# Three-expert adapter with layer norm: four buffers for the rescaled tile, a new order of each engine's head

## The diff under test

`normed` gets DEEP (4) buffers in place of PAR (2), and ScalarE's rescale waits for the shift of four tiles back in place of two. The tail of the sort (the table of store addresses) goes from VectorE to GpSimd, which was waiting at that point. GpSimd does the roots of tiles 0 to 2, with the sums of tiles 4 to 6, before its first shift. VectorE takes the low half of the third slot of wu from GpSimd, and copies the last bias row earlier; its first low half of wu moves behind the second `down_bias`, and both first scalings of tiles 2 and 3 come together later. ScalarE copies the upper bias rows before its first cast of x. TensorE's tiles 1 and 2 multiply the low half of g before the low half of wu. Two weight and x loads change places.

```diff
@@ -56,7 +56,7 @@
     EARLY = 3
-    WARM_UPS = 9, 4, 4, 2
+    WARM_UPS = 10, 4, 3, 2
     with ExitStack() as ctx:
         def sb(name, shape, dt=F32):
...
@@ -138,7 +139,7 @@
         var_eps = sb("var_eps", [P, DEEP])
         rstd = sb("rstd", [P, DEEP])
         scaled = sb("scaled", [P, DEEP, H])
-        normed = sb("normed", [P, PAR, H])
+        normed = sb("normed", [P, DEEP, H])
         res = sb("res", [P, FAR, H])
@@ -149,7 +150,7 @@
         y_ps = [ps(f"y_ps{i}", [P, H]) for i in range(YBANKS)]
         key_ps = hg_ps[1]
-        bd_banks = [y_ps[E][:], hg_ps[0][:, 0:E * BN - H]]
+        bd_banks = [y_ps[E][:], hg_ps[1][:, H - BN:H]]
         itok_in = sem("itok_in")
         wd_in = [sem(f"wd_in{e}") for e in range(E)]
...
@@ -305,10 +308,10 @@
             load_w_up(sp, 0, from_expert[0])
             load(2, 2, entries(2, 0, 2))
             load_w_up(sp, 1, from_expert[1])
-            for t in range(3, 5):
+            load(3, 3, entries(3, 0, 2))
+            load_w_up(sp, 2, from_expert[2])
+            for t in range(4, 6):
                 load(t, t, entries(t, 0, 2))
-            load_w_up(sp, 2, from_expert[2])
-            load(5, 5, entries(5, 0, 2))
             sp.dma_start(lnw_rows[:], rows_of(ln_w, P)).then_inc(lnw_in, 16)
             load(6, 6, entries(6, 0, 2))
             sp.dma_start(lnb_rows[:], rows_of(ln_b, P)).then_inc(lnb_in, 16)
@@ -353,7 +356,20 @@
             pool.wait_ge(const_ready, 6)
             pool.tensor_copy(pick[:], ident[:, 0:B_ROWS].unsqueeze(2).broadcast_to([P, B_ROWS, P])).then_inc(
                 pick_ready, 1)
-            pool.wait_ge(slots_ready, 2)
+
+            def mark(ins, steps):
+
+                ins.then_inc(marking, 1)
+                pool.wait_ge(marking, steps)
+
+            pool.wait_ge(rows_ready, 2)
+            pool.tensor_copy(slot_batch_f[:], slot_batch[:]).then_inc(marking, 1)
+            mark(pool.tensor_tensor(slot_step[:], key_f[:, 1:1 + SLOTS], key_f[:, 0:SLOTS], ALU.subtract), 2)
+            mark(pool.tensor_scalar(slot_same[:], slot_step[:], 0.0, float(B), ALU.is_equal, ALU.mult), 3)
+            mark(pool.tensor_tensor(slot_step[:], slot_same[:], slot_batch_f[:], ALU.add), 4)
+            mark(pool.tensor_copy(slot_store[:], slot_step[:]), 5)
+            pool.tensor_copy(io_table[:].rearrange("p (t n) -> p t n", n=3)[:, STORE_A_LAG:, 2],
+                             slot_store[:, 0:SLOTS:2]).then_inc(slots_ready, 1)
             def add_bias(t, c):
@@ -378,24 +394,34 @@
                 pool.wait_ge(normed_ready, t + 1)
                 if from_tile(t, FAR):
                     pool.wait_ge(stored[c % FAR], landed_count(t - FAR, c))
-                pool.tensor_tensor(res[:, c % FAR, :], normed[:, c % PAR, :], lnb_rows[:, ds(e * H, H)],
+                pool.tensor_tensor(res[:, c % FAR, :], normed[:, c % DEEP, :], lnb_rows[:, ds(e * H, H)],
                                    ALU.add).then_inc(res_ready, 1)
             pool.wait_ge(bu_last_ready, 1)
             pool.wait_ge(bu_ready, E - 1)
             for t in range(3):
                 add_bias(t, t)
-            w_up_low(pool, 1).then_inc(wu_lo_rest, 1)
+            w_up_low(pool, 1).then_inc(wu_lo_second, 1)
             add_bias(3, 3)
-            w_up_low(pool, 2).then_inc(wu_lo_rest, 1)
+
+            for t in range(3):
+                power(t, t)
+                add_bias(t + DEEP, t + DEEP)
+            shift(0, 0)
+            power(3, 3)
+            shift(1, 1)
+            add_bias(3 + DEEP, 3 + DEEP)
+            power(4, 4)
+            shift(2, 2)
+            add_bias(4 + DEEP, 4 + DEEP)
+            shift(3, 3)
             def body(t, c):
-                if exists(t - 1):
-                    shift(t - 1, c - 1)
+                shift(t - 1, c - 1)
                 power(t, c)
                 add_bias(t + DEEP, c + DEEP)
-            for t in range(FAR + 1):
+            for t in range(5, FAR + 1):
                 body(t, t)
             tiles(pool, body, FAR + 1, TILES - 1 - DEEP)
             power(LAST - 2, LAST - 2)
@@ -459,9 +485,9 @@
                 act.wait_ge(scaled_ready, t + 1)
                 act.wait_ge(rstd_ready, t + 1)
-                if from_tile(t, PAR):
-                    act.wait_ge(res_ready, t - PAR + 1)
-                act.activation(normed[:, c % PAR, :], scaled[:, c % DEEP, :], ACT.Copy,
+                if from_tile(t, DEEP):
+                    act.wait_ge(res_ready, t - DEEP + 1)
+                act.activation(normed[:, c % DEEP, :], scaled[:, c % DEEP, :], ACT.Copy,
                                scale=rstd[:, c % DEEP:c % DEEP + 1]).then_inc(normed_ready, 1)
             def wu_high(slot):
@@ -495,34 +521,34 @@
             for t in range(2):
                 load_half(act, t, 1, act.snap(head_regs[3 * t], min_val=0, max_val=B - 1))
             wd_high(2)
+            for e in range(E - 1):
+                keep_up_bias(e)
+            x_hi(0, 0)
+            x_hi(1, 1)
             for part in range(len(bd_banks)):
                 keep_down_bias(part)
-            x_hi(0, 0)
-            keep_up_bias(0)
-            x_hi(1, 1)
-            keep_up_bias(1)
+            seed(0, 0)
             wu_high(0)
             gelu(0, 0)
-            seed(0, 0)
             g_hi(0, 0)
             x_hi(2, 2)
+            gelu(1, 1)
             wu_high(1)
-            gelu(1, 1)
+            seed(1, 1)
             g_hi(1, 1)
+            gelu(2, 2)
             x_hi(3, 3)
-            seed(1, 1)
-            gelu(2, 2)
+            wu_high(2)
+            g_hi(2, 2)
+            seed(2, 2)
+
+            gelu(3, 3)
             x_hi(4, 4)
-            seed(2, 2)
-            wu_high(2)
-
-            g_hi(2, 2)
-            gelu(3, 3)
-            x_hi(5, 5)
             seed(3, 3)
             g_hi(3, 3)
             gelu(4, 4)
+            x_hi(5, 5)
             x_hi(6, 6)
             seed(4, 4)
             rescale(0, 0)
@@ -643,18 +669,16 @@
             dve.wait_ge(wd_hi_ready, 1)
             w_down_low(dve, 0).then_inc(wd_lo_ready, 1)
-            dve.tensor_copy(key_f[:], key_filled[:])
-            link(dve.tensor_scalar(slot_batch[:], key_filled[:, 1:1 + SLOTS], B - 1, None, ALU.bitwise_and))
+            dve.tensor_copy(key_f[:], key_filled[:]).then_inc(rows_ready, 1)
+            dve.tensor_scalar(slot_batch[:], key_filled[:, 1:1 + SLOTS], B - 1, None, ALU.bitwise_and).then_inc(
+                rows_ready, 1)
             dve.wait_ge(wd_hi_ready, 2)
             w_down_low(dve, 1).then_inc(wd_lo_ready, 1)
             dve.wait_ge(wd_hi_ready, 3)
             w_down_low(dve, 2).then_inc(wd_lo_ready, 1)
-            link(dve.tensor_copy(slot_batch_f[:], slot_batch[:]))
-            link(dve.tensor_tensor(slot_same[:], key_f[:, 1:1 + SLOTS], key_f[:, 0:SLOTS], ALU.is_equal))
-            link(dve.scalar_tensor_tensor(out=slot_store[:], in0=slot_same[:], scalar=float(B), in1=slot_batch_f[:],
-                                     op0=ALU.mult, op1=ALU.add))
-            dve.tensor_copy(io_view[:, STORE_A_LAG:, 2], slot_store[:, 0:SLOTS:2]).then_inc(slots_ready, 1)
+            dve.wait_ge(up_spread, E)
+            dve.tensor_copy(bu_rows[:, (E - 1) * H:E * H], y_ps[E - 1][:]).then_inc(bu_last_ready, 1)
             def x_lo(t, c):
@@ -720,29 +744,28 @@
                                          op0=ALU.mult, op1=ALU.add).then_inc(last_ready, 1)
             x_lo(0, 0)
-            dve.wait_ge(up_spread, E)
-            dve.tensor_copy(bu_rows[:, (E - 1) * H:E * H], y_ps[E - 1][:]).then_inc(bu_last_ready, 1)
             x_lo(1, 1)
             dve.wait_ge(bd_ready, len(bd_banks))
             down_bias(0, 0)
-            w_up_low(dve, 0).then_inc(wu_lo_first, 1)
+            down_bias(1, 1)
+            w_up_low(dve, 0).then_inc(wu_lo_ready, 1)
             g_lo(0, 0)
-            down_bias(1, 1)
             x_lo(2, 2)
             stats(0, 0)
-            g_lo(1, 1)
             dve.wait_ge(stats_ready, 1)
             down_bias(2, 2)
+            g_lo(1, 1)
             mean_var(0, 0)
             variance(0, 0)
             x_lo(3, 3)
             stats(1, 1)
+            dve.wait_ge(stats_ready, 2)
+            w_up_low(dve, 2).then_inc(wu_lo_ready, 1)
             g_lo(2, 2)
-            dve.wait_ge(stats_ready, 2)
+            mean_var(1, 1)
             down_bias(3, 3)
-            mean_var(1, 1)
             variance(1, 1)
             x_lo(4, 4)
             scale(0, 0)
@@ -755,7 +778,16 @@
             variance(2, 2)
             x_lo(5, 5)
             scale(1, 1)
+
+            stats(3, 3)
+            g_lo(4, 4)
+            dve.wait_ge(stats_ready, 4)
+            down_bias(5, 5)
+            mean_var(3, 3)
+            variance(3, 3)
+            x_lo(6, 6)
             scale(2, 2)
+            scale(3, 3)
             def body(t, c):
...
@@ -873,21 +904,20 @@
             def up(t, c, e):
                 w0 = e * (KB * H)
+                early = isinstance(t, int) and 0 < t < E
```

(79 more changed lines are left out.)

## The computation

```python
B, S, H = 64, 64, 512; BN = 256; E = 3
Wd, bd, Wu, bu = W_down[stream], b_down[stream], W_up[stream], b_up[stream]
g, b = ln_w[stream], ln_b[stream]
h = jnp.einsum('bsh,bhk->bsk', x, Wd) + bd[:, None, :]
h = jax.nn.gelu(h, approximate=False)
h = jnp.einsum('bsk,bkh->bsh', h, Wu) + bu[:, None, :]
h = x + h
mean = jnp.mean(h, axis=-1, keepdims=True)
var = jnp.mean(jnp.square(h - mean), axis=-1, keepdims=True)
h = (h - mean) * jax.lax.rsqrt(var + 1e-5)
return h * g[:, None, :] + b[:, None, :]
```

## The kernel as it stood

| what | before |
|---|---|
| time, median of 3 runs (lowest, highest) | 145.44 us (144.79, 146.06) |
| profiled execution: its own time, its span | 146.48 us, 144.3 us |
| busy: TensorE matmul, VectorE, ScalarE, GpSimd | 130.2, 111.7, 85.7, 106.4 us |
| 20 to 26 us: TensorE busy, granted clock | 4.79 us, 1.00 |
| 26 to 32 us | 5.51 us, 1.00 |
| 32 to 38 us | 6.00 us, 1.00 |
| 38 to 44 us | 1.90 us, 0.77 |
| 44 to 50 us | 6.00 us, 0.66 |
| 60 to 120 us | 60.00 us, 1.00 |
| 131 to 144 us (tail) | 7.12 us, 0.99 |

### Its profile

How to read it: one execution, slowest core, us unless ns; L and a number is a source line. 1 busy time by engine, 2 the same in 40 slices (tenths; PEclk the granted TensorE clock), 3 DMA queues, 4 the chain that set the end, 5 groups by cost and what they waited for, 6 DMA issues and landing times.

```text
span 144.3 us, 4085 instructions
## 1 busy us (share of the span) xinstructions
PE 130.2 (90%) x850; PEld 116.8 (81%) x851; DVE 111.7 (77%) x275; ACT 85.7 (59%) x177; POOL 106.4 (74%) x113
## 2 busy tenths in 40 slices
PE   6899896899619999999999999999999999999840
PEld 6799795789518999999999999999999899998620
DVE  1896954869427588978897988888888888888993
ACT  1675749526446466657766666666666667666710
POOL 6000696925598388889889888998898889988961
PEclk9999999999975899999999999999999999999999
DMA  2959899844214434455444555545555653332366
GB/s 53 350 164 259 286 322 319 236 145 137 57 35 133 119 103 145 145 148 148 145 145 148 145 145 148 145 145 145 147 165 148 173 130 73 77 79 45 74 168 184
DMA packets 13200, 21.94 MB, mean 152 GB/s; under 512 B 2297, under 2 KB 3842, under 8 KB 13186
## 3 DMA queue, kind: packets, MB, share of 16 engines
q1 hardware_dynamic: 8802, 15.74, 36.1%
q10 hardware_dynamic: 4384, 6.05, 15.7%
HBM read 13.39 MB, written 8.65 MB: 153 GB/s over the span
## 4 chain that ended last, share of the span: by engine, by line
PE 62%; POOL 4%; DVE 3%; issue 1%; ACT 1%; POOLq 1%; ACTq 1%; DVEq 0%
PE hg_ps L861 25%; PE y_ps L894 25%; PE xT_ps L847 7%; PE hg_ps L870 4%; POOL res L381 2%; DVE res L718 1%; POOL rstd L370 1%; POOL xb L364 1%; DVE y_ps L709 1%; POOLq L208 1%; ACT normed L464 0%; DVE r_stats L682 0%; ACTq L433 0%; DVE hb L670 0%; ACT y_ps L456 0%
## 5 line engine op out<-in xcount | busy, mean ns | idle before, releaser
L381 POOL TENSOR_TENSOR res<-normed,lnb_rows 128x512 f32<-128x512 f32 x31 | 39.9, 1287 | 18.4 <-ACT normed L464 18.3
L364 POOL TENSOR_TENSOR xb<-x_sb,bu_rows 128x512 f32<-128x512 f32 x33 | 43.7, 1326 | 12.6 <-ACT bu_rows L486 12.6
L444 ACT ACTIVATE g<-hb 128x256 f32<-128x256 f32 x33 | 13.8, 418 | 35.8 <-DVE hb L670 35.7
L894 PE MATMUL y_ps<-wu_hi,gT_hi 128*128 x66 | 23.9, 444 | 6.3 <-ACT gT_hi L449 5.1
L682 DVE BATCH_NORM_STATS2 r_stats<-y_ps 128x6 f32<-128x512 f32 x33 | 23.0, 697 | 8.2 <-issue 4.4
L861 PE MATMUL hg_ps<-wd_hi,xT_hi 128*128 x132 | 24.3, 307 | 0.0
L464 ACT ACTIVATE normed<-scaled,rstd 128x512 f32<-128x512 f32 x31 | 22.4, 724 | 2.4 <-issue 2.4
L662 DVE TENSOR_TENSOR xT_lo<-xT_ps,xT_hi 128x512 fp32r<-128x512 f32 x33 | 22.7, 689 | 1.0 <-ACT xT_hi L439 1.0
L703 DVE SCALAR_TENSOR_TENSOR scaled<-y_ps,r_mv,lnw_rows 128x512 f32<-128x512 f32 x31 | 22.9, 743 | 0.0
L894 PE MATMUL y_ps<-wu_lo,gT_hi 128*128 x66 | 21.1, 402 | 0.5 <-POOL wu_lo L258 0.5
L861 PE MATMUL hg_ps<-wd_lo,xT_hi 128*128 x132 | 21.4, 285 | 0.0
(11 more groups left out here) (87 smaller groups left out, 157.0 us busy)
## 6 DMA issues: line engine op xcount, KB each, us to landing
x_sb<-in_x_dram SPq DMA_DIRECT2D x64, 128.0 KB, 2.8
out_dram<-res ACTq DMA_DIRECT2D x33, 128.0 KB, 2.4
out_dram<-res SPq DMA_DIRECT2D x33, 128.0 KB, 2.3
wd<-in_L_cond_W_down_dram ACTq DMA_DIRECT2D x3, 512.0 KB, 4.9
wu<-in_L_cond_W_up_dram SPq DMA_DIRECT2D x3, 512.0 KB, 4.8
lnw_rows<-in_L_cond_ln_w_dram SPq DMA_DIRECT2D x1, 768.0 KB, 6.3
lnb_rows<-in_L_cond_ln_b_dram SPq DMA_DIRECT2D x1, 768.0 KB, 8.0
x_sb<-in_x_dram ACTq DMA_DIRECT2D x2, 128.0 KB, 2.8
```

Source lines behind the costliest of these rows:

```text
L364: pool.tensor_tensor(xb[:, c % DEEP, :], x_sb[:, c % FAR, :], bu_rows[:, ds(e * H, H)], ALU.add).then_inc(xb_ready, 1)
L381: pool.tensor_tensor(res[:, c % FAR, :], normed[:, c % PAR, :], lnb_rows[:, ds(e * H, H)], ALU.add).then_inc(res_ready, 1)
L894: mm = pe.matmul(y_ps[c % YBANKS][:], g_half[:, c % PAR, k * P:(k + 1) * P], w_half[:, ds(w0 + k * H, H)], start=False, stop=(n == 2 and k ...
```

## On the chip

Faster: a run takes 3.6% less time than it did.

The kernel after takes 139.77 us (139.51 to 141.14) beside 145.22 us of the kernel before on the same chip: ratio 0.9637, 95% interval [0.9559, 0.9715], so 5.45 us less, and faster beyond doubt. Its profiled execution took 139.64 us with a span of 137.6 us, against 146.48 us and 144.3 us.

A forecast was written before the change was run, and what follows sets the result against it. The prediction took TensorE to set the time, at 3.47 us per tile once running freely; 145.4 less 4.1 (stall) and 2.7 (clock) plus 0.2 (head) gave 138.8 us, between 137.2 and 141.5.

The forecast's parts named there:

- one stall before the y matmuls of tile 5: In the head, TensorE's 4.10 us wait before tile 5 was expected to go with GpSimd's new order: 4.1 us gained.
- The clock, 2.7 us expected: From 42.65 to 48.86 us a tile took 6.21 us in place of 3.47; without the idle time, 2.7 us gained.
- The four buffers: In the head, with four normed buffers ScalarE no longer waits for the shifts; no separate size given.
- The head's loss of 0.2 us: VectorE's later low half of wu delays the first y tile about 1.2 us, mostly absorbed by gaps; net 0.2 us lost.
- The sort's tail, put at nothing: On GpSimd in the head, it lands in 12.6 us of idle time and costs nothing.
- The sum, 138.8 us: Whole kernel: 145.4 - 4.1 - 2.7 + 0.2 = 138.8 us.
- The rival, that the stall only moves: GpSimd's early roots wait for VectorE's variances, first shifts move, clock falls as before: 146.6 us; slower by over 1%: 0.02.

## Looking back

### Why the prediction was right, and where it was not

**The main cause: GpSimd's order in the head.** The forecast said that one stall before the y matmuls of tile 5 stood out, and that doing the first roots and the sums of tiles 4 to 6 ahead of the first shift would remove it. That held. The wait fell from 4.10 us to 0.60 us, and the time from 145.22 us to 139.77 us. With GpSimd's new order alone put into the kernel before, the time was 139.65 us, beside 139.77 us for the whole change; with GpSimd's old order put back into the kernel after, it was 145.99 us, no faster than the kernel before beside it (145.67 us, ratio 1.001 [0.9955, 1.0066]). So neither the buffers nor the other engines' new order carries the gain.

**The mechanism was a crossing of two queues, and the forecast had half of it.** It traced tile 5's cast of gT to the seed and sum of tile 6, and those to a shift which waited 1.45 us. It did not name the other arm: ScalarE itself stood still for 2.36 us in front of the rescale of tile 2, which needs a root that GpSimd had behind that shift. The order of roots, not only of sums, was therefore part of the stall. By the rows the sum came last: the root of tile 2 ended at 40.32 us, the sum of tile 6 at 41.54, and ScalarE's seed started at 41.62 after a wait of 0.17 us. How much either alone would have given was not tried.

**The clock, 2.7 us expected.** The forecast took the slow clock behind the stall as its consequence. This was shown directly: 14 small matmuls that kept TensorE busy inside the stall left tile 5 where it was and brought the kernel before from 145.83 us to 143.39 us, with a granted clock of 1.00 between 38 and 50 us (its output is wrong, but its own instructions are the same). Full speed is 2.4 GHz and the lower level 1.2 GHz: a pair of y matmuls took 1.22 us behind the stall and 0.73 us where it was filled. The size: 2.4 us there, 5.96 - 3.49 = 2.47 us between the profiles of before and after, the latter from tile 5's y matmuls to tile 6's. The forecast's 2.7 us was read to a row at 48.86 us, which is not the start of tile 6's y matmuls; that is at 48.61. The Trainium skill, "TensorE: Matmul & The Clock Gate", section "HAM oscillation — how this bites in real kernels", tells of matmul groups that run cold because the engine waited before them; this case's trace agrees, with clocks of 0.77 and 0.66 behind the wait of 4.10 us, and 1.00 behind one of 1.01 us. One execution differs: with four buffers alone and the same wait of 4.10 us, the first pair behind it still ran at full speed, 0.73 us.

**The four buffers: the step that failed.** The forecast said that with four normed buffers ScalarE no longer waits for the shifts, as a part of removing the stall. No wait for a buffer was there to remove: the only idle time in front of ScalarE's 31 rescales in the profile of before is the one of 2.36 us, and the shift whose buffer tile 2 needs, that of tile 0, had ended at 35.33 us, 5.4 us before the rescale began. Four buffers alone gave 145.28 us, ratio 0.9964 [0.9922, 1.0006] to the kernel before; the kernel after with two buffers took 140.20 us (139.47 to 140.55), ratio 0.9613 [0.9535, 0.9692], beside 0.9637 of the whole change.

**The head's loss of 0.2 us: wrong in its sign up to tile 4.** The forecast had VectorE's later low half of wu delay the first y tile by 1.2 us, mostly absorbed later. The delay is 0.35 us: the second pair of that tile, the first to need the low half, starts 18.52 - 17.61 = 0.91 us behind the first pair in the kernel after, 18.63 - 18.07 = 0.56 us in the kernel before. Then the new heads gain. Tile 1's y matmuls waited 1.21 us for ScalarE's seed in the kernel before and wait for nothing in the kernel after:

```profile
18.07 0.73 PE L894 MATMUL y_ps<-wu_hi,gT_hi 128*128 x2 [0.47 <-ACT gT_hi L449]
18.63 0.62 PE L894 MATMUL y_ps<-wu_lo,gT_hi 128*128 x2
...
23.45 0.73 PE L894 MATMUL y_ps<-wu_hi,gT_hi 128*128 x2 [1.21 <-ACT y_ps L456]
```

```profile
17.61 0.73 PE L924 MATMUL y_ps<-wu_hi,gT_hi 128*128 x2
18.52 0.70 PE L924 MATMUL y_ps<-wu_lo,gT_hi 128*128 x2 [0.18 <-DVE wu_lo L261]
...
22.12 0.73 PE L924 MATMUL y_ps<-wu_hi,gT_hi 128*128 x2
```

In the three profiles with the new heads tile 4's y matmuls start at 33.57 to 34.01 us, in the five with the old at 34.09 to 34.83 us: about 0.7 us earlier, mean against mean (33.73 and 34.45). But it is given back, at places whose cause was not followed up: from tile 4 to tile 5 takes 4.33 us in the kernel after, 4.17 us with GpSimd's order alone, and behind tile 6 the kernel after needs 96.16 us against 95.72 us (137.5 - 41.78). So the two end alike, 139.77 and 139.65 us.

**The sort's tail, put at nothing.** The forecast said that it lands in time in which GpSimd stood idle. In the kernel after it ends at 12.82 us and GpSimd's first sum of x and bias starts 0.55 us behind it, at 13.37, although the last of the bias rows was there at 11.44 + 0.68 = 12.12 us; ScalarE's first seed then waited 1.00 us for that sum:

```profile
11.44 0.68 DVE L681 COPY bu_rows<-y_ps 128x512 f32<-128x512 f32 x1
...
12.60 0.22 POOL L371 COPY io_table<-slot_store 1x33 int32<-1x33 int32 x1
...
13.37 3.93 POOL L380 TENSOR_TENSOR xb<-x_sb,bu_rows 128x512 f32<-128x512 f32 x3 [0.55 <-issue]
...
14.69 0.59 ACT L482 COPY y_ps<-xb 128x512 f32<-128x512 f32 x1 [1.00 <-POOL xb L380]
```

So by these rows the tail held the first sum up. The sum still starts earlier than in the kernel before (15.72 us), and whether the total would be shorter without the tail there was not tried.

**The sum, 138.8 us against 139.77 us: one execution's losses taken from the median.** The forecast took 4.1 us of stall and 2.7 us of clock from the median of 145.4 us and added 0.2 us for the head. The profiled execution of before, from which the terms were read, took 146.48 us, 1.04 us more than that median. Against its own execution the sum comes close: 146.48 - 6.6 = 139.9 us, measured 139.64. That it comes so close is in part luck: the terms measured 3.5 us of idle time (0.60 us is left) and 2.47 us of clock, each less than forecast, and the head, forecast as a loss of 0.2 us, made up for them. One source of the spread is visible: from tile 5 to tile 6 the profile of before lost 5.96 - 3.47 = 2.49 us to the clock, that of the kernel with four buffers alone, with the same wait of 4.10 us, 5.04 - 3.47 = 1.57 us. The 19 runs of the kernel before with a median of 145.67 us fit such a spread: in 9 of them the mean granted clock was 0.973 to 0.975 and the time 145.76 us on average, in 7 it was 0.982 to 0.985 and 144.99 us (the three longest, 146.38 to 147.38 us at 0.975, are left out). The profiled execution had 0.974, that with four buffers 0.984.

**The rival, that the stall only moves.** It said that the early roots wait for VectorE's variances. They do: GpSimd waited 2.26 us in front of the root of tile 2. But the wait was paid out of time that it had: it finished the sum of tile 6 at 32.67 us, and ScalarE's seed of tile 6 began only at 36.93.

### What to carry to other kernels

When engines work through in-order queues, look in the head for a pair that wait for each other's later items: here a cheap root (0.55 us) stood behind a shift (the last sum, 1.26 us) that waited for ScalarE, and ScalarE's queue stood behind the root. Put what others wait for ahead of what only a store waits for, and test that order alone before widening buffers: a buffer helps only where some wait names it. Price a stall of TensorE with the slow clock behind it, and take terms read from one profiled execution off that execution's time, not off the median: the clock's loss behind one and the same stall differed by 0.9 us between two executions here.

### What was not expected of the hardware

**The clock falls at different moments behind the same wait.** In the kernel before, the first pair of y matmuls behind the 4.10 us took 1.22 us, so it ran slow at once. With four buffers alone the first pair took 0.73 us, full speed, and the pairs behind it 0.91 and 1.05 us: it fell only after the work had resumed.

**GpSimd's small steps were slow beside VectorE.** The sort's tail in the kernel after, with VectorE's work at the same time:

```profile
8.93 2.59 DVE L255 TENSOR_TENSOR wd_lo<-wd,wd_hi 128x1024 fp32r<-128x1024 f32 x2
...
9.07 1.26 POOL L367 TENSOR_TENSOR slot_step<-key_f 1x66 f32<-1x66 f32 x1
...
10.41 1.43 POOL L368 TENSOR_SCALAR slot_same<-slot_step 1x66 f32<-1x66 f32 x1
...
11.93 0.32 POOL L369 TENSOR_TENSOR slot_step<-slot_same,slot_batch_f 1x66 f32<-1x66 f32 x1
```

Steps on 66 numbers took 1.26 and 1.43 us while VectorE did its two low halves of wd (8.93 to 11.52), and 0.32 us right after. The Trainium skill, "SBUF — State Buffer", section "SBUF: two separate sides", says that these two engines lock a shared pair of ports against each other: whichever starts first has it for its whole instruction, and a VectorE operation with two SBUF inputs takes part against a GpSimd operation that reads SBUF. The rows fit that, as the slow steps end at 10.33 and 11.84 us, each soon after one of VectorE's two operations; no run took the neighbour away, so the cause is not shown. Nor was it free: the first sum of x and bias began only behind these steps, at 13.37 us. A price read for an operation on either engine can change with the neighbour: a low half of wu, 128x1024 each time, took VectorE 2.24 us in the kernel before and 2.10 and 1.39 us in the kernel after.
